# Second expert round read back from DRAM, first down pass in front of the second up pass

### Which function is being tuned?

```python
logits = x @ Wr + br
idx = jnp.argmax(logits, axis=-1)
probs = jax.nn.softmax(logits, axis=-1)
gates = jnp.take_along_axis(probs, idx[..., None], axis=-1)[..., 0]
...
for ei in range(E):          # 8 experts, D = 256, F = 1024
    h = jax.nn.gelu(xf @ W1[ei] + b1[ei], approximate=False)
    y = h @ W2[ei] + b2[ei]
    mask = (idxf == ei).astype(xf.dtype)
    out = out + y * (gf * mask)[:, None]
...
h = _layernorm(h + out)
```

### What does the change do?

Round 1 takes its rows out of `xr` like the later rounds, so the second permutation and gather are gone, and ACT copies the turned rows of round 1. On PE, `down(0)` stands behind `up_bias(1)`, in front of `turn(1)` and `up(1)`; between `up(1)` and `up(2)` no down pass is left. From `turn(3)` on the order is as before. On DVE, `finish(0)` comes in front of `turn_hidden(1)`.

```diff
@@ turn, on PE @@
-                if r > 2:
-                    pe.wait_ge(turn_ready, r - 2)
+                if r > 1:
+                    pe.wait_ge(turn_ready, r - 1)
@@ PE @@
             up(0)
-            gather(1)
             up_bias(1)
-            pe.wait_ge(gather_ready, 2 * KT)
+            down(0)
+            turn(1)
+            pe.wait_ge(turn_ready, 1)
             up(1)
             n_rounds = rounds_in_use(pe)
             turn(2)
-            down(0)
             up_bias(2)
-            pe.wait_ge(turn_ready, 1)
+            pe.wait_ge(turn_ready, 2)
             up(2)
             turn(3)
             down(1)
             up_bias(3)
-            pe.wait_ge(turn_ready, 2)
+            pe.wait_ge(turn_ready, 3)
             up(3)
...
-                    pe.wait_ge(turn_ready, r - 1)
+                    pe.wait_ge(turn_ready, r)
@@ DVE @@
             keep_gathered(0)
-            place_rows(1, 0, 2)
-            place_rows(1, 2, NT)
...
             n_rounds = rounds_in_use(v)
-            keep_gathered(1)
...
             turn_hidden(0)
+            finish(0)
             turn_hidden(1)
-            finish(0)
             turn_hidden(2)
@@ ACT @@
             def keep_turned(r):
-                a.wait_ge(turn_mm, r - 1)
+                a.wait_ge(turn_mm, r)
...
             hidden(0)
-            hidden(1)
             n_rounds = rounds_in_use(a)
-            for r in range(2, RF):
+            for r in range(1, RF):
                 keep_turned(r)
                 hidden(r)
```

### Where does the old version spend its time?

How to read it: one execution, slowest core, us unless ns; L and a number is a source line. 1 busy time by engine, 2 the same in 40 slices (tenths; PEclk the granted TensorE clock), 3 DMA queues, 4 the chain that set the end, 5 groups by cost and what they waited for, 6 DMA issues and landing times.

```text
span 207.0 us, 4202 instructions
## 1 busy us (share of the span) xinstructions
PE 170.0 (82%) x1620; PEld 117.1 (57%) x1620; DVE 106.9 (52%) x345; ACT 55.7 (27%) x137; POOL 68.7 (33%) x94
## 2 busy tenths in 40 slices
PE   2999949856887798569999999499999999976630
PEld 2677525445766687356778877486655555542210
DVE  0038494985557759691001688554527438445050
ACT  2013313355343332455540002602113123110000
POOL 3020576893199998870000000036001011010101
PEclk9999988998899999996999999769999999999696
DMA  6999912509993002999969100002699999999100
GB/s 191 319 417 414 291 38 62 141 15 200 278 418 135 0 0 57 402 434 424 437 275 336 73 2 0 0 29 85 217 413 407 424 416 419 418 416 398 50 6 14
DMA packets 11471, 46.95 MB, mean 227 GB/s; under 512 B 1405, under 2 KB 6527, under 8 KB 8120
## 3 DMA queue, kind: packets, MB, share of 16 engines
q1 hardware_dynamic: 10936, 45.45, 58.1%
q0 software_dynamic: 512, 1.19, 1.6%
HBM read 43.80 MB, written 3.03 MB: 226 GB/s over the span
## 4 chain that ended last, share of the span: by engine, by line
PE 50%; POOL 15%; DVE 14%; DMA 14%; issue 4%; SPq 1%; ACT 0%; POOLq 0%; DVEq 0%
PE bank L762 9%; PE bank L677 8%; PE bank L744 8%; DMA expert_w<-we_in 7%; PE bank L666 7%; DMA expert_w<-v_scratch 5%; PE bank L477 4%; POOL expert_w L1279 4%; PE bank L715 4%; POOL expert_w L1269 3%; PE bank L506 3%; DVE expert_w L837 2%; POOL biasb L1281 2%; DVE scr L867 2%; POOL mid L1286 2%
## 5 line engine op out<-in xcount | busy, mean ns | idle before, releaser
L762 PE MATMUL bank<-expert_w,scr 128*32 128x256 f32 x384 | 24.9, 397 | 3.8 <-DMA expert_w<-we_in 3.8
L1305 POOL DMA_INDIRECT out<-res,eti x6 | 5.9, 987 | 53.9 <-DVE res L1081 53.9
L744 PE MATMUL bank<-expert_w,scr 128*32 128x256 f32 x384 | 22.2, 380 | 1.7 <-DMA expert_w<-we_in 1.7
L1298 POOL DMA_INDIRECT chunk_rows<-pay,rowi x5 | 5.4, 1090 | 46.8 <-DVE rowi L1026 45.5
L762 PEld LDWEIGHTS bank<-expert_w,scr 128*32 128x32 f32 x384 | 12.6, 115 | 14.2 <-DMA expert_w<-we_in 5.2
L1201 ACT ACTIVATE scr<-bank 128x256 f32<-128x256 f32 x24 | 9.2, 383 | 40.4 <-PE bank L744 40.4
L477 PE MATMUL bank<-expert_w 128*128 128x256 f32 (+1 forms) x60 | 16.4, 431 | 3.9 <-DMA expert_w<-tokw_in 3.9
L666 PE MATMUL bank<-nT,expert_w 128*128 128x256 f32 (+1 forms) x64 | 17.9, 436 | 0.0
L677 PE MATMUL bank<-w,scr 128*128 128x256 f32 (+1 forms) x80 | 17.6, 380 | 0.0
L744 PEld LDWEIGHTS bank<-expert_w,scr 128*32 128x32 f32 x384 | 11.5, 110 | 10.3 <-DMA expert_w<-we_in 2.7
L677 PEld LDWEIGHTS bank<-w,scr 128*128 128x128 f32 (+1 forms) x80 | 14.3, 180 | 3.2 <-issue 0.3
(11 more groups left out here) (150 smaller groups left out, 282.3 us busy)
## 6 DMA issues: line engine op xcount, KB each, us to landing
expert_w<-we_in SPq DMA_DIRECT2D x8, 2048.0 KB, 16.2
expert_w<-we_in SPq DMA_DIRECT2D x16, 1024.0 KB, 12.6
expert_w<-xT_in SPq DMA_DIRECT2D x6, 288.0 KB, 4.2
expert_w<-v_scratch SPq DMA_DIRECT2D x3, 360.0 KB
chunk_rows<-pay SPq DMA_DIRECT2D x1, 1032.0 KB, 15.0
scr<-chunk_rows SPq DMA_DIRECT2D x2, 516.0 KB, 4.2
expert_w<-w_in SPq DMA_DIRECT2D x1, 1024.0 KB, 10.9
w<-w_in SPq DMA_DIRECT2D x1, 1024.0 KB, 12.3
```

The lines of the kernel that those rows point to most:

```text
L744: last = pe.matmul(bank[s][g * SL:(g + 1) * SL, 0:FG], xeT[:, r % 2, k, s * SL:(s + 1) * SL], w1_of(e, g, k), start=False, stop=(k == KT - 1))
L762: last = pe.matmul(y[s * SL:(s + 1) * SL, 0:D], ehT[:, r % 2, s, j * SL:(j + 1) * SL], w2_of(place(r, s), j), start=False, stop=(j == FT - 1))
```

### How fast was the old version?

| what | us |
|---|---|
| time, median of 3 runs | 209.64 |
| the profiled execution's own time | 209.01 |
| its span | 207.0 |
| PE busy | 170.0 (82%) |
| DVE busy | 106.9 (52%) |
| POOL busy | 68.7 (33%) |
| ACT busy | 55.7 (27%) |
| first gather / second gather on PE (L715), 20 matmuls each | 4.70 / 3.08 |
| last load in the chain of waits (L419): issued, time to landing | at 179.21, 14.39 |
| what follows it: 58 matmuls of the last down pass (L762) | at 193.64, 5.05 |

### Did it help?

The change makes the kernel slower by about 1.3%. The median of 20 runs is 211.8 us after and 208.66 us before.

What follows compares the result with a forecast made beforehand. The prediction took spare-expert loads on full DMA engines to bound the kernel from 149 us on. A 2.2 us idle gap added to 209.64 us gave 211.8 us, with a range of 210.3 to 213.8 us.

Steps and rivals of the forecast that it cites:

- the loads limit the kernel from 149 us on: From 149 us spare-expert loads bound the kernel, with DMA engines full at 414 to 417 GB/s and slack on PE.
- the second up pass would end near 154.1: On PE, the second up pass waits for the read-back, starts near 150.5 and ends near 154.1 us, before 150.6.
- the third load go out near 155.5: On SyncE, the third spare load waits for the second up pass and moves from 151.98 to about 155.5 us.
- 3.7 was reckoned with: The read-back, issued at 145.69 us, was to land 3.7 us later, at 149.4 us.
- The two loads queued before it: In the DMA queue, the read-back (1.06 MB) and two 1.05 MB loads last 7.6 us at 414 GB/s, to 155.1.
- the ready down loads would stand behind that load: SyncE issues in order, so loads made possible by the earlier down pass stand behind the third spare load.
- The size of the gap, 2.2 us: DMA engines stand idle for about 2.2 us before the third load flows, and the kernel's end moves by that gap.
- the refill: On the DMA engines, a transfer issued at 155.5 us flows in full about 1.8 us later.
- the forecast of 211.8 us: Whole kernel: 209.64 us plus the 2.2 us gap gives 211.8 us, range 210.3 to 213.8 us.
- slower by over 1%: Whole kernel: chance 0.52 for slower by over 1%, 0.44 for within 1%, 0.04 for faster by over 1%.
- The case in which no gap opens: Strongest opposing case: read-back a little sooner, more left in the DMA queue, no gap, time stays at 209.5 us.
- PE's clock fall in its new wait: Should PE's clock fall while it waits for the read-back, the gap grows by some 1.5 us more.

### Why was the prediction right?

The main cause is that the DMA engines run dry for a while. SyncE issues the 1 MB loads of spare experts in program order, and its third load waits for the end of PE's second up pass. The change takes the rows of the second round from a read-back, which PE has to wait for, and puts the first down pass in front of the second up pass. That moves the end of the up pass to about 154.6 us from 150.6, the third load goes out at 155.90 instead of 151.98 us, and the DMA engines, full at about 415 GB/s before, drop to 236 GB/s from 155 to 160 us and 362 GB/s from 160 to 165 us. That is 2.7 us of transfers, and the last 58 matmuls, which wait for the last load, start 2.7 us later. With the changed order on PE left as it is, and only two ready down loads issued ahead of the wait, the kernel took 208.77 us, a ratio of 0.9972 (0.9935 to 1.001) to the kernel before: all of the loss comes back. With PE left as it was before, and the third load held until the third up pass, the kernel took 215.63 us, a ratio of 1.0324. A shorter hold, until the first down pass, opened a gap too, but its ratio of 1.0023 (0.9965 to 1.0081) does not show it: the start of the last matmuls moved by 1.9 us, and in the profiled execution 1.4 us of that came back in a higher clock of PE at the end.

Point by point:

- That the loads limit the kernel from 149 us on, and that PE has slack there, was right. Removing a gather of 3.08 us from PE brought nothing. On PE itself little of it was left anyway: the first gather began 0.72 us later than in the profile before, and the third up pass 0.46 us later (155.40 against 154.94). The waits for the read-back (0.98 us) and ACT's copy (0.47 us) and the transposes (0.44 us) took most of the rest.
- That the second up pass would end near 154.1 and the third load go out near 155.5 was right within 0.5 us: the pass ended at 154.6 and the load went out at 155.90. The read-back itself was issued 0.2 us later than before and took 4.0 us to land, where 3.7 was reckoned with. The two loads queued before it were taken to last until 155.1 us, and the rate falls there: 401 GB/s from 154 to 155 us, 131 in the next microsecond.
- That the ready down loads would stand behind that load was right. They were possible at 149.0 us and went out at 157.94. The Trainium skill, in "DMA: Bandwidth & Descriptors", section "Anatomy of one DMA — SWDGE (gpsimd) path", says that the DMA engines do not wait on semaphores, and that any wait happens on the issuing sequencer. The trace agrees, for loads issued by SyncE: its longest wait for an up pass grew from 2.7 to 5.5 us, and when the loads issued before that wait had been moved, the rate fell to 236 GB/s.
- The size of the gap, 2.2 us, was a little small. The term that was off is the refill: a transfer was taken to flow in full 1.8 us behind its issue, for which the prediction gave no row. In the kernel after the rate was 131, 115 and 180 GB/s in the three microseconds from 155 us on, so the engines were not quite idle, and 369 from 158 to 159 us, 2.1 us and more behind the issue. Up to 160 us the loss was (405 - 236) x 5 / 416 = 2.0 us, but the next five microseconds cost 0.65 us more, at 362 GB/s. By then it is no lack of loads: four had been issued by 158.8 us, and the DMA engines show a busy share of 0.99 from 160 to 165 us, so the same bytes took them longer. With the first down pass moved and the gather kept, the rate was 398 GB/s in that window; in the kernel before with the shorter hold it was 416. Why the bytes took longer stays open.
- That the forecast of 211.8 us was met to the digit is partly chance. It stood on a base of 209.64 us, the median of three runs, and a rise of 2.2 us; over 20 runs the base is 208.66 us, and the ratio gives a rise of 2.8 us. That this counts as slower by over 1%, which had a chance of 0.52, is itself close: the interval begins at 0.93%.
- The case in which no gap opens did not come: the read-back was not sooner (it landed at 149.9 us). Nor did PE's clock fall in its new wait; it stayed at 1.00. With the read-back taken over but the first down pass left behind the second up pass, the wait was 3 us and the clock did fall. The second up pass then took 6.30 us for 3.66, 2.6 us more, where the prediction had put such a fall at some 1.5 us.

### What carries over to other kernels?

When the DMA engines are the limit, a change on the compute engines is to be priced by what it does to the issue of transfers: find the wait that the next load stands at, and compare its end with the time at which the queue runs dry. An idle stretch there need not be seen on the compute engine, which here stayed busy for 26 us more; it is seen in the GB/s of the windows, and at the end in a longer time to landing. SyncE issued its loads in program order here, so a load that is ready should not stand behind a wait for one that is not: moving two ready loads in front of such a wait was worth the whole loss here.

### What did the runs show of the hardware?

The same last 58 matmuls took 3.64 us at a granted clock of 1.00 (2.4 GHz) in the two kernels with held loads, and 4.96 to 5.33 us in the others, where the clock stood at 0.50 (1.2 GHz) for about three microseconds of them. Up to 1.7 us of the end hangs on this. What decides it the runs do not show: right in front of these matmuls PE stood idle for 1.8 us in all seven kernels. In the kernel before, the clock fell in that idle stretch; in the kernel after, it fell about 0.7 us into the matmuls; in the two kernels with held loads it did not fall.

The DMA engines, once empty, did not start again at full rate: in the kernel before with the shorter hold, the third load was issued at 154.26 us, and the rate was 172 GB/s from 155 to 156 us, 287 in the next microsecond and 426 in the one after. With the longer hold, the load was issued at 162.06 us, and the rate was 61, 156 and 381 GB/s in the three microseconds from 162 us on.
